# Folding the fourth diagonal key tile of each attention step into the banks, exp and buffers of the second

**Profile.** One profiled execution on the slowest core, in us unless ns is written; L12 is line 12 of the kernel. 1 busy time (PEld: TensorE's weight loads), 2 busy tenths in 40 slices (PEclk: granted clock), 3 DMA queues, 4 the chain that ended last, 5 costly groups with the idle time before them and its releaser, 6 DMA issues.

```text
span 2794.3 us, 50746 instructions
## 1 busy us (share of the span) xinstructions
PE 2553.0 (91%) x20416; PEld 1568.5 (56%) x20416; DVE 1851.9 (66%) x2412; ACT 1614.5 (58%) x2104; POOL 982.3 (35%) x1137
## 2 busy tenths in 40 slices
PE   4889999999999999998999999998999999999997
PEld 4655555444576655554567665555447665554444
DVE  5566767867357677777546677777745767677761
ACT  1336565666745566556664556656666465655674
POOL 5434243222264434123135434314215452422113
PEclk9889999999999999999999999999999999999998
DMA  2211100100111110110021111110001201101000
GB/s 74 48 36 25 38 15 13 35 17 13 40 25 42 23 39 13 24 28 13 13 51 25 40 25 28 25 28 13 18 19 40 51 17 37 23 13 29 15 2 16
DMA packets 57080, 76.02 MB, mean 27 GB/s; under 512 B 11664, under 2 KB 31760, under 8 KB 56848
## 3 DMA queue, kind: packets, MB, share of 16 engines
q1 hardware_dynamic: 56848, 72.78, 10.8%
HBM read 11.93 MB, written 8.39 MB: 7 GB/s over the span
## 4 chain that ended last, share of the span: by engine, by line
PE 76%; ACT 9%; DVE 8%; issue 4%; POOL 2%; DMA 1%; SPq 0%; ACTq 0%; POOLq 0%; DVEq 0%
PE ring L837 35%; PE pvb L973 16%; PE ring L953 10%; PE ring L929 10%; ACT pw L821 7%; DVE part L745 6%; PE ring L833 3%; PE ring L937 2%; POOL xn L622 1%; ACT L821 1%; POOL pw L646 1%; DMA xs<-in_L_attn_x 1%; DVE xs L777 0%; DVE xs L716 0%; ACT gel L813 0%
## 5 line engine op out<-in xcount | busy, mean ns | idle before, releaser
L745 DVE TENSOR_REDUCE part<-ring 128x2 f32<-128x1024 f32 (+3 forms) x1152 | 1309.7, 1163 | 413.8 <-PE ring L937 208.8
L821 ACT ACTIVATE pw<-ring 128x1024 f32<-128x1024 f32 (+2 forms) x1152 | 1094.5, 980 | 746.0 <-PE ring L953 740.4
L929 PE MATMUL ring<-kbuf,qring 64*128 64x512 f32 (+3 forms) x2560 | 538.4, 429 | 79.9 <-ACT pw L821 45.5
L973 PE MATMUL pvb<-pw,vall 128*17 128x512 f32 (+3 forms) x5120 | 596.7, 539 | 13.9 <-ACT pw L821 6.5
L636 POOL TENSOR_TENSOR gl<-gel,gh 128x512 fp32r<-128x512 f32 x256 | 332.8, 1308 | 750.2 <-DVE gh L708 750.2
L953 PE MATMUL ring<-qring,kbuf 64*128 64x512 f32 (+3 forms) x2560 | 515.2, 425 | 80.4 <-ACT pw L821 46.9
L646 POOL TENSOR_SCALAR_AFFINE_SELECT pw<-pw 128x256 f32<-128x256 f32 (+1 forms) x384 | 186.7, 488 | 799.1 <-ACT pw L821 797.9
L929 PEld LDWEIGHTS ring<-kbuf,qring 64*128 64x128 f32 x2560 | 244.7, 189 | 341.2 <-ACT pw L821 120.5
L953 PEld LDWEIGHTS ring<-qring,kbuf 64*128 64x128 f32 x2560 | 229.7, 186 | 367.7 <-ACT pw L821 133.7
L708 DVE CAST gh<-gel 128x512 fp32r<-128x512 f32 x256 | 151.6, 593 | 257.3 <-ACT gel L813 176.1
L837 PE MATMUL ring<-w2h,gh 128*128 128x256 f32 x1024 | 311.2, 304 | 1.8 <-DVE xs L716 1.8
(11 more groups left out here) (86 smaller groups left out, 2511.5 us busy)
## 6 DMA issues: line engine op xcount, KB each, us to landing
kbuf<-dnh SPq DMA_DIRECT2D x128, 128.0 KB
qring<-dnh SPq DMA_DIRECT2D x128, 128.0 KB
xs<-in_L_attn_x SPq DMA_DIRECT2D x16, 512.0 KB, 3.9
kbuf<-dnl SPq DMA_DIRECT2D x64, 128.0 KB
qring<-dnl SPq DMA_DIRECT2D x64, 128.0 KB
out<-xs SPq DMA_DIRECT2D x16, 512.0 KB, 2.9
vall<-in_L_ffn_w SPq DMA_DIRECT2D x2, 1024.0 KB, 6.4
qring<-mhl SPq DMA_DIRECT2D x128, 8.0 KB
```

Of the source, the lines that this page charges most:

```text
L745: nc.vector.tensor_reduce(row, scores, axis=AX.X, op=ALU.max).then_inc(s_max, 1)
L821: nc.scalar.activation(pw[:, i % PSLOTS, :, 0:w], two(kind, x_)[:, :, 0:w], ACT.Exp, scale=SCALE).then_inc(s_exp, 1)
L929: last = nc.tensor.matmul(pair[:, u, a * w:(a + 1) * w], qring[rows, s % QSLOTS, q, i * P:(i + 1) * P], kbuf[rows, PAIRS * g + q, c * BLK: ...
L973: last = nc.tensor.matmul(pvb[32 * h:32 * h + VW, BLK - w:BLK], vall[:, kt, HG * g + h, :], pw[:, i % PSLOTS, h % 2, a:a + w], start=kt == ...
```

**Starting point.**

| what | value |
|---|---|
| median of 3 runs (lowest, highest) | 2796.61 us (2795.61, 2802.55) |
| profiled execution: time, span | 2796.01 us, 2794.3 us |
| granted TensorE clock, mean of the span | 0.98 |
| TensorE matmul (PE) busy | 2553.0 us, 91% |
| VectorE (DVE) busy | 1851.9 us, 66% |
| ScalarE (ACT) busy | 1614.5 us, 58% |
| GpSimd (POOL) busy | 982.3 us, 35% |
| chain that ended last, by engine | PE 76%, ACT 9%, DVE 8%, issue 4%, POOL 2% |

**Task.**

```python
def _L0_attn_ref(x, W_attn, b_attn, W_proj, b_proj):
    B, T, C, H = (2, 512, 256, 16)
    D = C // H
    Bb, Tt, Cc = x.shape
    kqv = x @ W_attn + b_attn
    q, k, v = jnp.split(kqv, 3, axis=2)
    ...
    att = jnp.einsum('bhqd,bhkd->bhqk', q, k) * scale
    causal = jnp.tril(jnp.ones((Tt, Tt), dtype=bool))
    att = jnp.where(causal[None, None], att, -jnp.inf)
    att = jax.nn.softmax(att, axis=-1)
    y = jnp.einsum('bhqk,bhkd->bhqd', att, v)
    y = y.transpose(0, 2, 1, 3).reshape(Bb, Tt, Cc)
    return y @ W_proj + b_proj
...
x = x + 0.5 * _L0_ffn_ref(_layernorm(x, axis=-1), L0_ffn_w1, L0_ffn_b1, L0_ffn_w2, L0_ffn_b2)
x = x + _L0_attn_ref(_layernorm(x, axis=-1), L0_attn_W_attn, L0_attn_b_attn, L0_attn_W_proj, L0_attn_b_proj)
x = x + 0.5 * _L0_ffn_ref(_layernorm(x, axis=-1), L0_ffn_w1, L0_ffn_b1, L0_ffn_w2, L0_ffn_b2)
```

**Change tried.** Per step and pair of heads, the scores of the fourth diagonal tile (128 queries) are written behind those of the second (384 queries) in the same two banks, so that one item has 512 queries. The one exp that the fourth tile had for all four heads goes, and the exp of each item of the second tile grows from 768 to 1024 elements per partition. The buffer of the second tile is then kept until the values' product of the fourth. The triangle of the fourth tile becomes a second select on that buffer, and one semaphore count covers both. The exp now always takes all of its banks and buffer. `plan` gets the new items, waits and costs, so it draws up the orders and banks anew; its clock now counts whole nanoseconds, and equal due times are decided by the order of the kinds.

```diff
-def pairs_at(s, kt):
-    return (BOTH,) if 2 * score_width(s, kt) <= BLK else range(PAIRS)
+def scores_at(s, kt):
+
+    diagonal = kt - TPB * step_of(s)[2]
+    if diagonal == 2:
+        return [(s, kt, BOTH)]
+    return [(s, kt - 2 if diagonal == 3 else kt, p) for p in range(PAIRS)]
+
+
+def scored_width(s, kt):
+    return BLK if kt == TPB * step_of(s)[2] + 1 else score_width(s, kt)
...
-SCORES = [(s, kt, p) for s in range(NS) for kt in range(kts_of(s)) for p in pairs_at(s, kt)]
+SCORES = [x for s in range(NS) for kt in range(kts_of(s) - 1) for x in scores_at(s, kt)]
...
+def last_use(x):
+
+    return PV_NO[x[0], x[1] + 2 if x[1] == TPB * step_of(x[0])[2] + 1 else x[1]]
+
+
+LAST_S = [S_NO[s, kts_of(s) - 2, BOTH] for s in range(NS)]
...
-            w = score_width(*x[:2]) * both
+            w = scored_width(*x[:2]) * both
+            if engine == "POOL":
+                return (0.45, 0.9, 0.65)[x[1] % TPB]
...
+    def ns(time):
+        return round(1000 * time)
...
             elif kind == "S" and S_NO[x] >= PSLOTS:
-                yield "PE", "PV", SCORES[S_NO[x] - PSLOTS][:2]
+                yield "PE", "PV", VALUES[last_use(SCORES[S_NO[x] - PSLOTS])]
...
-                ready.append((when, kind, items[at], takes))
+                ready.append((when, len(ready), kind, items[at], takes))
...
-                    tri, heads = pw[:, i % PSLOTS, :, 0:P], [[0, 2]]
+                    exps = pw[:, i % PSLOTS, :, :]
+                    squares = [(exps[:, :, 0:P], [[0, 2]])]
                     if x_[2] == BOTH:
-                        w = score_width(*x_[:2])
-                        tri = pw[:, i % PSLOTS, :, 0:2 * w].rearrange("p u (q w) -> p u q w", q=2)[:, :, :, 0:P]
-                        heads = [[0, 2], [0, 2]]
-                    nc.gpsimd.affine_select(out=tri, in_=tri, compare_op=ALU.is_ge, fill=0.0, base=0,
-                                            pattern=[*heads, [1, P]], channel_multiplier=-1).then_inc(s_mask, 1)
+                        squares = [(exps.rearrange("p u (q w) -> p u q w", q=2)[:, :, :, 0:P], [[0, 2], [0, 2]])]
+                    elif x_[1] % TPB == 1:
+                        squares.append((exps[:, :, BLK - P:BLK], [[0, 2]]))
+                    for tri, heads in squares:
+                        done = nc.gpsimd.affine_select(out=tri, in_=tri, compare_op=ALU.is_ge, fill=0.0, base=0,
+                                                       pattern=[*heads, [1, P]], channel_multiplier=-1)
+                    done.then_inc(s_mask, 1)
...
-                    w = score_width(*x_[:2]) * (2 if x_[2] == BOTH else 1)
                     act.wait_ge(s_sc, i + 1)
                     if i >= PSLOTS:
-                        act.wait_ge(s_pv, PV_NO[SCORES[i - PSLOTS][:2]] + 1)
-                    nc.scalar.activation(pw[:, i % PSLOTS, :, 0:w], two(kind, x_)[:, :, 0:w],
+                        act.wait_ge(s_pv, last_use(SCORES[i - PSLOTS]) + 1)
+                    nc.scalar.activation(pw[:, i % PSLOTS, :, :], two(kind, x_),
                                          ACT.Exp, scale=SCALE).then_inc(s_exp, 1)
...
+                    if kt == TPB * qb + 1:
+                        for u in range(2):
+                            rows = slice(KR * u, KR * (u + 1))
+                            last = nc.tensor.matmul(pair[:, u, w:BLK],
+                                                    kbuf[rows, PAIRS * g + p, (kt + 2) * P:(kt + 3) * P],
+                                                    qring[rows, s % QSLOTS, p, w:BLK], start=True, stop=True)
                     last.then_inc(s_sc, 1)
...
-                    both = pairs_at(s, kt)[0] == BOTH
-                    newest = (s, kt, pairs_at(s, kt)[-1])
+                    held = scores_at(s, kt)
+                    newest = held[-1]
...
-                        i = S_NO[s, kt, BOTH if both else h // 2]
-                        a = h // 2 * w if both else 0
+                        i = S_NO[held[h // 2 % len(held)]]
+                        a = h // 2 * w if len(held) == 1 else BLK - w if kt == TPB * qb + 3 else 0
```

More of the change, by code:

```diff
@@ L105 @@
 M_AT = {m: (i, len(ms)) for ms in M_OF for i, m in enumerate(ms)}
-LAST_S = [S_NO[s, kts_of(s) - 1, BOTH] for s in range(NS)]
+def last_use(x):
+    return PV_NO[x[0], x[1] + 2 if x[1] == TPB * step_of(x[0])[2] + 1 else x[1]]
+LAST_S = [S_NO[s, kts_of(s) - 2, BOTH] for s in range(NS)]
 LAST_PV = [PV_NO[s, kts_of(s) - 1] for s in range(NS)]
@@ L121 @@
     "DVE": dict(LN=1.39, T=0.73, C=0.7, R=0.73, V=0.73, QK=0.79, N=0.29, MT=0.32, YT=0.84, YC=0.73, O=1.27),
-    "POOL": dict(LN=1.09, X=1.27, B=1.32, C=1.37, S=0.45),
+    "POOL": dict(LN=1.09, X=1.27, B=1.32, C=1.37),
     "SP": dict(LOAD=0.6, QH=3.0, QK=1.2, MT=1.2, STORE=0.6),
@@ L190, in due_at, with us @@
         return 0.0
-    def cost(engine, kind, x):
+    def us(engine, kind, x):
         if kind in COST[engine]:
@@ L235, in awaited @@
             elif kind == "PV":
[L236 to L239, removed]
+                for y in scores_at(*x):
+                    yield "ACT", "S", y
+                    if y in DIAG_NO:
+                        yield "POOL", "S", y
                         yield "DVE", "V", (x[0] // NG, 1)
@@ L326, in plan @@
     heads = {e: dict.fromkeys(WORK[e], 0) for e in WORK}
-    free_at = dict.fromkeys(WORK, 0.0)
-    bank_free = [0.0] * BANKS
-    events, facts = {0.0}, {}
+    free_at = dict.fromkeys(WORK, 0)
+    bank_free = [0] * BANKS
+    events, facts = {0}, {}
     table, mode = "S", ""
-    never = 1e9
+    never = 10 ** 9
     left = sum(len(items) for kinds in WORK.values() for items in kinds.values())
@@ L347, in plan @@
                 if item not in facts:
-                    facts[item] = list(awaited(*item)), due_at(*item[1:]), cost(*item)
+                    facts[item] = list(awaited(*item)), due_at(*item[1:]), ns(us(*item))
                 needs, when, takes = facts[item]
-                begin = max((ends.get(x, never) for x in needs), default=0.0)
+                begin = max((ends.get(x, never) for x in needs), default=0)
                 if begin > now:
@@ L358, in plan @@
                     when += STAY * (tiles_of(kind) != mode) - 1000 * (kind == "U" and items[at][3] > 0)
-                ready.append((when, kind, items[at], takes))
+                ready.append((when, len(ready), kind, items[at], takes))
             open_banks = [b for b in range(BANKS) if bank_free[b] <= now]
             kept = False
-            for when, kind, x, takes in sorted(ready):
+            for when, order, kind, x, takes in sorted(ready):
                 need, place = 0, ()
@@ L377, in plan @@
             if engine == "PE":
-                takes += SWITCH if tiles_of(kind) != mode else STALL if now > free_at["PE"] + 0.02 else 0.0
+                takes += ns(SWITCH if tiles_of(kind) != mode else STALL if now > free_at["PE"] + 20 else 0)
                 mode = tiles_of(kind)
             if engine == "ACT" and kind in ("U", "S") and kind != table:
-                takes += TABLE
+                takes += ns(TABLE)
                 table = kind
             free_at[engine] = now + takes
-            done = now + takes + (4.1 if kind == "LOAD" else AFTER[engine])
+            done = now + takes + ns(4.1 if kind == "LOAD" else AFTER[engine])
             ends[engine, kind, x] = done
```

**After the run.** Run time stayed within half a per cent, down by 0.42%.

The changed kernel takes 2786.37 us in the median (2783.90 to 2793.96, 5 runs) against 2798.38 us (5 runs) of the kernel before: a ratio of 0.9958, 95% interval 0.9939 to 0.9977. Timed again in another set of runs it took 2786.38 us (12 runs) against 2792.30 us (29 runs), 0.9981 (0.9969 to 0.9993).

A forecast was written before the change was run, and what follows sets the result against it. It took TensorE, busy for 91% of the span, as the bound. About 5 us fewer bank waits, with small start savings and longer-held banks either way, summed to about -5 us: 2791 us, range 2768 to 2814 us.

The forecast's parts named there:

- The sign: Whole kernel: faster by over 0.3% had chance 0.38, within 0.3% 0.37, slower by over 0.3% 0.25.
- The exp's time: ScalarE: 64 exps of 597 ns go, 128 grow from 815 to 1028 ns, saving 10.9 us of 1098 us.
- 11.8 us more of selects: GpSimd: 64 selects of 640 ns become 128 of 412 ns, +11.8 us on an engine busy a third of the span.
- a like part of the waits for banks: TensorE: 64 of 1152 score items go, 5.6%; the same share of 92 us of waits for exps is 5 us.
- can only shorten TensorE's idle time: TensorE: every matmul keeps its width and number, so only idle time can shrink, some 92 us of it bank waits.
- A new plan: All engines: the newly drawn plan may shift the waits by about 5 us either way.
- The danger named, the buffers: ScalarE: next step's exp waits for the fourth tile's product, 0.5 us at 64 steps; half reaching TensorE gives about 2808 us.

**Why the prediction was right on the sign and wrong on the mechanism.**

**The sign and the range held, the size was uncertain.** It foretold 2791 us, 5 us faster, in a range from 2768 to 2814 us. Measured were 2786.4 us twice, 12 us faster in one set of runs and 6 us in another (ratios 0.9958 and 0.9981). That the 5 us came so near is luck: the waits from which they were worked out did not shorten the time, as follows.

**The exp's time was sized about right and is worth some 2 us.** It foretold 10.9 us less of exps on ScalarE; the trace shows 14.0 us less (1097.8 to 1083.8 us). On GpSimd it foretold 11.8 us more of selects, and 6.7 us more were measured. ScalarE's time is mostly off the path. With nearly all of the fourth tile's exp left out in the kernel before, 26.6 us less of exps made the kernel 3.9 us faster, about 0.15 us for each, by which 14.0 us would be worth 2 us (an estimate); with the folded exp taken in two pieces, 7.4 us more of exps did not show in the time (0.9980 of the kernel before against 0.9981).

**The step that failed: a like part of the waits for banks, taken as less idle time of TensorE.** It held that the change can only shorten TensorE's idle time, took 5.6% of the 92 us for which TensorE waited for an exp, as 5.6% of the score items go, and called these 5 us the gain. The trace shows those waits 24 us shorter and those for row maxima 22 us longer, 149.6 us together before and 147.2 us after. TensorE's idle time did not fall (241.3 us before, 243.5 and 245.0 us in two profiles after); what fell is its busy time, from 2553.0 us to 2543.8 and 2547.2 us, for the same 20416 matmuls. And with the same items gone but the old order kept, the waits for an exp were 93.3 us, no shorter than before: it is the order that moves them, not the number of items.

**The main cause of the measured outcome** is the order that the planner drew up for the folded items, and in it, by the estimate below, less time at TensorE's lower clock. With the fold put into the old order the kernel took 2810.8 us, 0.42% slower than the kernel before: the second tile's product of the values then waited 10.2 us, 7.8 us of them for GpSimd's selects, of which it now has two, where it had waited 0.4 us before and waits 1.9 us in the new order. With the fold and its own order, in one set of runs, the mean granted clock went from 0.9813 to 0.9832. If span times one minus the clock is counted as lost to the lower clock, the loss went from 52.3 to 46.9 us, which is 5.4 of the 6.3 us by which the mean span fell; since the span of one kernel goes with this loss by only 0.75 us for each, some 4 us are the likelier share. No run changed the clock alone. The trace of the kernel before shows how such a loss can arise: TensorE waits 1.01 us for banks that an exp still has to drain (the exp stood behind a table load of 1.28 us on ScalarE), is busy for 1.79 of 3 us, and in the next 3 us its mean clock is 0.56, with matmuls 0.43 us apart instead of 0.23. The prediction did not speak of the clock.

**A new plan was given too little.** It said that a new plan may shift the waits by 5 us either way. One planner constant moved from 1.0 to 1.1 made the kernel before 9 us slower (2804.6 against 2795.3 us) and the changed one some 14 us faster (2772.1 against 2786.4 us, of two sets of runs). The range, 23 us either way, had room for that; the sum had not. The planner's whole nanoseconds and tie rule, by themselves, moved the kernel before by 0.1%, within the noise.

**The danger named, the buffers, did not come.** It feared that the exp of the next step would wait for the fourth tile's product, up to 2808 us. Exps waited for products of the values for 1.3 us before and 1.9 us after, and 0.5 us with the fold in the old order. In the old order the fold's price lay elsewhere, in the products that wait for the selects.

**What stays open.** The fold was faster in all pairs of plans that were drawn up alike, or nearly so, for both kernels (by 8 us with the old arithmetic of the planner, by 32 us with the constant at 1.1, where the two kernels also differ in that arithmetic). But these are few pairs, and 6 to 12 us are no more than one constant moves. Which place of the new order spares the lower clock was not isolated. In the two profiles with the constant at 1.1 it is spread over the attention: the clock is 0.98 and 0.97 from 300 to 500 and from 1900 to 2300 us without the fold, 1.00 and 0.99 with it. In the pair as timed the first 300 us differ: their clock is 0.91 before and 0.93 in the second profile after, and the rest up to 2700 us has 0.99 in both. The first profile after, of the longest run, has 0.91 there too, and a span only 2.1 us shorter than before. The planner's estimate for the third tile's select went from 0.45 to 0.65 us with the change; what that does to the order was not timed by itself.

**What to carry to other kernels.**

Where a static order keeps an engine at 91%, a change of the items is two changes: time the new items in the old order too, and the old items in another order, before a gain of half a per cent is put down to the items. Read span and granted clock of every run side by side: a few microseconds of waiting in clusters can cost again as lower clock. What an off-path engine saves is worth what a run with that saving alone shows, here about 0.15 us for each us.

**What the runs showed of the hardware that was not expected.**

Executions of one kernel on one chip scatter by their granted clock: 29 runs of the kernel before lie between 2784.2 us (clock 0.984) and 2803.0 us (0.978), while span times clock stays at 2739.6 us with a standard deviation of 2.2 us. The two profiles of the changed kernel, 4.9 us apart in span, differ in the first 300 us, with 0.91 and 0.93 of the clock. Two exps on ScalarE, one right behind the other, overlap: 128 pieces of 389 ns, 49.8 us in all, behind pieces of 815 ns made the exps busy for only 7.4 us more than the undivided ones of 1027 ns.

The lower clock does not follow every idle stretch. In the second profile of the changed kernel TensorE was busy for 2.80 of 4 us and kept its clock in the stretch behind it:

```profile
1163.00:1167.00 4.00, 2.80 (x33) 1.53 (x30) 3.88 (x5) 3.86 (x6) 1.27 (x1) 1.00 0.00 0
1167.00:1170.00 3.00, 3.00 (x21) 1.49 (x19) 2.18 (x4) 1.83 (x3) 0.00 (x0) 1.00 0.02 5
```
